# Down projection in pairs of token tiles, with seven block products for half of its inner rows

**Trace summary.** How to read it: one execution, slowest core, us unless ns; L and a number is a source line. 1 busy time by engine, 2 the same in 40 slices (tenths; PEclk the granted TensorE clock), 3 DMA queues, 4 the chain that set the end, 5 groups by cost and what they waited for, 6 DMA issues and landing times.

```text
span 3375.4 us, 55022 instructions; the slowest of 8 cores (3368.4 to 3375.4 us)
## 1 busy us (share of the span) xinstructions
PE 3175.6 (94%) x16878; PEld 1489.6 (44%) x16878; DVE 2352.4 (70%) x4512; ACT 1354.2 (40%) x1857; POOL 55.2 (2%) x65
## 2 busy tenths in 40 slices
PE   1376999999999999999999999999999999999997
PEld 0132444444444444444444444444444444444443
DVE  3576677767776776777677667777766776776674
ACT  5764334333433333343334333333433343333432
POOL 2111000000000000000000000000000000000000
PEclk9687999999999999999999999999999999999999
DMA  9786434433443344343434434443443344444433
GB/s 302 241 228 167 92 79 92 91 93 81 96 92 88 86 94 94 76 94 90 92 83 92 90 88 86 95 93 77 94 90 91 84 95 93 88 86 95 90 72 72
DMA packets 755571, 347.80 MB, mean 103 GB/s; under 512 B 719827, under 2 KB 719956, under 8 KB 752980
## 3 DMA queue, kind: packets, MB, share of 16 engines
q1 hardware_dynamic: 743556, 276.12, 37.4%
q0 software_dynamic: 11728, 68.16, 6.2%
HBM read 135.47 MB, written 33.55 MB: 50 GB/s over the span
## 4 chain that ended last, share of the span: by engine, by line
PE 88%; DMA 5%; issue 2%; DVE 2%; ACT 2%; SPq 1%; POOL 0%; DVEq 0%; ACTq 0%; POOLq 0%
PE pF L575 25%; PE pF L583 25%; PE pF L656 24%; PE pS L534 6%; PE pF L666 3%; PE pS L602 2%; PE pF L618 1%; DMA xqT<-rows_b 1%; DMA wd<-wgT 1%; ACT wide L815 1%; DMA expT<-exp 1%; DMA wd<-wdT 0%; SPq L370 0%; DMA qkraw<-qk 0%; DMA small<-wdT 0%
## 5 line engine op out<-in xcount | busy, mean ns | idle before, releaser
L575 PE MATMUL pF<-wg,xqT 128*128 128x512 fp8e4 x4032 | 956.1, 380 | 9.3 <-ACT gsb L845 9.3
L583 PE MATMUL pF<-wu,xqT 128*128 128x512 fp8e4 x4032 | 954.1, 379 | 3.6 <-DVE h_sb L1121 3.6
L656 PE MATMUL pF<-wd,hqT 128*128 128x512 fp8e4 x3968 | 948.0, 380 | 6.7 <-DMA hqT<-hq_b 6.7
L845 ACT ACTIVATE gsb<-pF,xst 128x512 f32<-128x512 f32 x510 | 350.4, 687 | 825.6 <-PE pF L575 813.9
L575 PEld LDWEIGHTS pF<-wg,xqT 128*128 128x128 bf16 x4032 | 395.0, 98 | 487.3 <-issue 13.9
L583 PEld LDWEIGHTS pF<-wu,xqT 128*128 128x128 bf16 x4032 | 384.7, 98 | 424.4 <-issue 8.5
L1121 DVE SCALAR_TENSOR_TENSOR h_sb<-pF,xst,gsb 128x512 f32<-128x512 f32 x504 | 376.7, 747 | 249.3 <-ACT gsb L845 160.6
L656 PEld LDWEIGHTS pF<-wd,hqT 128*128 128x128 bf16 x3968 | 347.7, 98 | 315.6 <-issue 9.4
L780 ACT ACTIVATE exp<-pS,nmax 128x384 bf16<-128x384 f32 (+1 forms) x512 | 278.8, 573 | 287.9 <-DVE nmax L1172 200.4
L1127 DVE TENSOR_REDUCE hst<-h_sb 128x1 f32<-128x512 f32 x512 | 345.9, 676 | 0.2 <-DVE wu L994 0.2
L1172 DVE TENSOR_REDUCE nmax<-pS 128x1 f32<-128x384 f32 (+1 forms) x512 | 281.4, 550 | 55.5 <-DVE pS L1168 1.8
(11 more groups left out here) (140 smaller groups left out, 1921.2 us busy)
## 6 DMA issues: line engine op xcount, KB each, us to landing
xb<-x SPq DMA_DIRECT2D x64, 512.0 KB, 4.0
xr<-x SPq DMA_DIRECT2D x64, 512.0 KB, 4.0
y<-xr SPq DMA_DIRECT2D x64, 512.0 KB, 3.6
wd<-wdT POOLq DMA_DIRECT2D x12, 1024.0 KB, 10.7
wide<-wgT POOLq DMA_DIRECT2D x5, 2048.0 KB, 26.9
wide<-wuT POOLq DMA_DIRECT2D x5, 2048.0 KB, 20.7
small<-wdT POOLq DMA_DIRECT2D x16, 512.0 KB, 5.2
expT<-exp SPq DMA_TRANSPOSE x512, 2.3
```

The costliest lines, as they stand in the source:

```text
L575: mm = e.matmul(out=bank(2 * n + 2), lhsT=xqT[t % 2][:, k * 128:(k + 1) * 128], rhs=wg_sb[:, k, n * 512:(n + 1) * 512], start=(k == 0), st ...
L583: mm = e.matmul(out=bank(2 * n + 3), lhsT=xqT[t % 2][:, k * 128:(k + 1) * 128], rhs=wu_sb[:, k, n * 512:(n + 1) * 512], start=(k == 0), st ...
L656: e.matmul(out=bank(nb), lhsT=hqT[:, k * 128:(k + 1) * 128], rhs=wd_sb[:, k, nb * 512:(nb + 1) * 512], start=(k == 0), stop=False)
L845: e.activation(out=g_sb[n % 2][:], in_=source, func=AF.Silu, scale=xst[t % 3][:, 25:26]).then_inc(Ss, 1)
```

**Old kernel.**

| | before |
|---|---|
| time, median of 3 runs (lowest to highest) | 3381.41 us (3378.78 to 3487.61) |
| span of the profiled execution, slowest core | 3375.4 us |
| granted TensorE clock, cores | 0.979 to 0.981 |
| TensorE busy | 3175.6 us, 94%, 16878 matmuls |
| VectorE busy | 2352.4 us, 70% |
| ScalarE busy | 1354.2 us, 40% |
| mean busy share of the DMA engines, by slices after the start | 30 to 40% |

**Reference program.**

```python
xn  = layernorm(x)                                   # x: 16 x 4096 x 1024, f32
qk, v = split(xn @ w_qkv.T)                          # 8 heads of 64; queries and keys are the same qk
out = softmax(rot(q) @ rot(k).T, masked to the window) @ v   # windows of 128, one before and one after
attn = out @ w_out.T                                 # 512 -> 1024
g   = silu(act_quant(xn) @ weight_quant(w_gate).T)   # 1024 -> 4096
u   = act_quant(xn) @ weight_quant(w_up).T           # 1024 -> 4096
ffn = act_quant(g * u) @ weight_quant(w_down).T      # 4096 -> 1024
return x + attn + ffn
```

**Patch.** The inner 4096 rows of the down projection are cut in two halves. The first 2048 rows of two tiles a and b (3 and 4, 5 and 6, up to 61 and 62) form a product of 2 x 2 blocks: a0, a1, b0, b1 (128 tokens x 1024 rows) by b11, b12, b21, b22 (1024 rows x 512 columns). It is computed with seven block products, P1 to P7, of 8 matmuls each. The other 2048 rows are computed as before (`rest`). The sums of blocks of h (s1, s2 and b0 - a0, in f16) are formed on VectorE, those of the weights (t2, t3, t4 and b12 - b11, in fp8) once on GpSimd. Products that several outputs share stay in bank 0: VectorE reads the bank, adds it to the output rows in `xr`, and TensorE goes on adding to the same bank. The down projection of tile t-2 now runs in stage t. h is quantised, decoded to f16 inside `h_sb` and transposed in three pieces in the stage of its own tile. For tiles from 4 on there is one buffer each for x and for its transposed form, in place of two. Tile 2 is done in two halves in stages 3 and 4, tile 63 alone at the end.

```diff
+        slot_of = [dict(a0=4, a1=5, b0=8, b1=9, s1=2, s2=3)]
+        for _ in range(N_PAIRS):
+            o = slot_of[-1]
+            slot_of.append(dict(a0=o["b0"], a1=o["a0"], b0=o["a1"], b1=o["s1"], s1=o["s2"], s2=o["b1"]))
+        rest16 = {"a": f16(hq_b[:, 2048:4096]), "b": f16(hqT[:, 0:2048])}
...
+        DOWN_A = ("P1", "P6", "P7", "W", "P4", "X")
+        DOWN_B = ("P5", "P2", "P3", "Z", "Y")
+        READ_A = ("P1", "P6", "P7", "W", "X")
+        READ_B = ("P5", "Z", "Y")
...
+        b11 = lambda k: wd_sb[:, k, 0:512]
+        b12 = lambda k: wd_sb[:, k, 512:1024]
+        b21 = lambda k: wd_sb[:, 8 + k, 0:512]
+        b22 = lambda k: wd_sb[:, 8 + k, 512:1024]
+        rest_l = lambda k: wd_sb[:, 16 + k, 0:512]
+        rest_r = lambda k: wd_sb[:, 16 + k, 512:1024]
...
+            e.wait_ge(Vwd, 32)
+            e.wait_ge(Vy, 2)
+            for i in range(2):
+                lo = 4 * i
+                e.tensor_tensor(out=diff3[:, lo:lo + 4, :], in0=wd_sb[:, 8 + lo:12 + lo, 512:1024],
+                                in1=wd_sb[:, lo:lo + 4, 512:1024], op=OP.subtract, saturate=False).then_inc(Pt, 1)
+            e.wait_ge(Tsim, 16)
+            e.wait_ge(Pt, 2)
...
+            def down_a(t):
+                p, tp, a = pair_of(t - 2), t - 1, t - 2
+                if p == 0:
+                    e.wait_ge(Pt, 8)
+                e.wait_ge(LdHq[0], 16 * (a + 1 - 2))
+                e.wait_ge(Ss, 8 * (t + 1))
+                run(0, piece(p, "b0"), b11, 0, 8, start=True, stop=True).then_inc(Td, 1)
+                scores(tp, 4)
+                e.wait_ge(LdHq[2], 16 * (a - 2))
+                e.wait_ge(Vp, 8 * (t + 1))
+                run(1, rest16["a"], rest_r, 0, 8, start=True)
+                scores(tp, 5)
+                e.wait_ge(Vs, 4 * p + 3)
+                e.wait_ge(Vr, read(p, "P1"))
+                run(0, piece(p, "s2"), t2, 0, 8, stop=True).then_inc(Td, 1)
+                scores(tp, 6)
+                run(1, rest16["a"], rest_r, 8, 16)
+                scores(tp, 7)
+                e.wait_ge(Vr, read(p, "P6"))
+                run(0, piece(p, "a0"), t3, 0, 8, stop=True).then_inc(Td, 1)
+                add_attention(1, a, 1).then_inc(Td, 1)
+                if t + 1 < NT:
+                    project(t + 1, 0)
+                values(tp, 0)
+                e.wait_ge(Vr, read(p, "P7"))
+                run(0, piece(p, "a1"), t4, 0, 8).then_inc(Td, 1)
+                values(tp, 1)
+                run(0, rest16["a"], rest_l, 0, 4)
+                values(tp, 2)
+                run(0, rest16["a"], rest_l, 4, 8)
+                values(tp, 3)
+                run(0, rest16["a"], rest_l, 8, 12)
+                values(tp, 4)
+                run(0, rest16["a"], rest_l, 12, 16)
+                values(tp, 5)
+                add_attention(0, a, 0).then_inc(Td, 1)
+                values(tp, 6)
+                values(tp, 7)
+                if t + 1 < NT:
+                    project(t + 1, 1)
+
+            def down_b(t):
+                p, tp, b = pair_of(t - 3), t - 1, t - 2
+                if t < NT:
+                    e.wait_ge(Ss, 8 * (t + 1))
+                else:
+                    e.wait_ge(Vr, read(p, "X"))
+                run(0, piece(p, "s1"), b12, 0, 8, start=True, stop=True).then_inc(Td, 1)
+                scores(tp, 4)
+                e.wait_ge(LdHq[1], 16 * (b - 2))
+                if t < NT:
+                    e.wait_ge(Vp, 8 * (t + 1))
+                run(1, piece(p, "b1"), b21, 0, 8, start=True).then_inc(Td, 1)
+                scores(tp, 5)
+                e.wait_ge(LdHq[2], 16 * (b - 2))
+                run(1, rest16["b"], rest_l, 0, 4)
+                e.wait_ge(Vs, 4 * p + 4)
+                e.wait_ge(Vr, read(p, "P5"))
+                run(0, piece(p, "s2"), b22, 0, 8).then_inc(Td, 1)
+                scores(tp, 6)
+                run(0, rest16["b"], rest_r, 0, 8)
+                scores(tp, 7)
+                run(0, rest16["b"], rest_r, 8, 16)
+                add_attention(0, b, 1).then_inc(Td, 1)
+                if t + 1 < NT:
+                    project(t + 1, 0)
+                values(tp, 0)
+                run(1, rest16["b"], rest_l, 4, 8)
+                values(tp, 1)
+                values(tp, 2)
+                run(1, rest16["b"], rest_l, 8, 12)
+                values(tp, 3)
+                values(tp, 4)
+                run(1, rest16["b"], rest_l, 12, 16)
+                values(tp, 5)
+                add_attention(1, b, 0).then_inc(Td, 1)
+                values(tp, 6)
+                values(tp, 7)
+                if t + 1 < NT:
+                    project(t + 1, 1)
+
+            def last_down():
+                p = N_PAIRS
+                for i in range(3):
+                    e.wait_ge(LdHq[i], 16 * (NT - 3))
+                e.wait_ge(Vr, read(p - 1, "Z"))
+                run(0, piece(p, "a0"), b11, 0, 8, start=True)
+                run(0, piece(p, "a1"), b21, 0, 8)
+                run(0, rest16["a"], rest_l, 0, 16)
+                add_attention(0, NT - 1, 0).then_inc(Tout, 1)
+                e.wait_ge(Vr, read(p - 1, "Y"))
+                run(1, piece(p, "a0"), b12, 0, 8, start=True)
+                run(1, piece(p, "a0"), b11, 0, 8)
+                run(1, piece(p, "a1"), b22, 0, 8)
+                run(1, rest16["a"], rest_r, 0, 16)
...
+                if t <= 4:
+                    for s in range(12):
+                        half_down(t - 3, shares[s] // 2, shares[s + 1] // 2)
+                        if s < 4:
+                            scores(tp, s + 4)
+                        if s >= 4:
+                            values(tp, s - 4)
                     project(t + 1, 0)
                     project(t + 1, 1)
-                output(tp)
+                    if t == 4:
+                        output(2)
+                elif t % 2:
+                    down_a(t)
+                else:
+                    down_b(t)
+            last_down()
...
+            def decode_piece(t, i):
+                e.wait_ge(Vhq, hq_count(t, i))
+                lo, hi = ((0, 1024), (1024, 2048), (2048, 4096))[i]
+                e.activation(out=decoded(i), in_=h_sb[:, lo:hi], func=AF.Identity,
                              bias=decode[:], scale=1.0).then_inc(Shq, 1)
...
-                for h in range(NH):
+                for h in range(5):
                     soften(tp, h)
+                if t < NT:
+                    decode_piece(t, 0)
+                soften(tp, 5)
+                if t < NT:
+                    decode_piece(t, 1)
+                soften(tp, 6)
+                soften(tp, 7)
+                if t < NT:
+                    decode_piece(t, 2)
+                if t + 1 < NT:
+                    swap_halves(t + 1)
...
+            def combine(p, i):
+                a, b = 3 + 2 * p, 4 + 2 * p
+                if i == 0:
+                    e.wait_ge(LdHq[0], 16 * (a - 2))
+                    e.wait_ge(LdHq[1], 16 * (a - 2))
+                    if p:
+                        e.wait_ge(Td, formed(p - 1, "P3"))
+                    else:
+                        e.wait_ge(Tout, 4)
+                    e.tensor_tensor(out=piece(p, "s1"), in0=piece(p, "a0"), in1=piece(p, "a1"),
+                                    op=OP.add).then_inc(Vs, 1)
+                elif i == 1:
+                    e.wait_ge(LdHq[0], 16 * (b - 2))
+                    e.wait_ge(Vs, 4 * p + 1)
+                    e.tensor_tensor(out=piece(p, "s2"), in0=piece(p, "s1"), in1=piece(p, "b0"),
+                                    op=OP.subtract).then_inc(Vs, 1)
+                elif i == 2:
+                    e.tensor_tensor(out=piece(p, "a0"), in0=piece(p, "b0"), in1=piece(p, "a0"),
+                                    op=OP.subtract).then_inc(Vs, 1)
+                else:
+                    e.wait_ge(LdHq[1], 16 * (b - 2))
+                    e.wait_ge(Td, formed(p, "P6"))
+                    e.wait_ge(Vs, 4 * p + 3)
+                    e.tensor_tensor(out=piece(p, "s2"), in0=piece(p, "b1"), in1=piece(p, "s2"),
+                                    op=OP.subtract).then_inc(Vs, 1)
+
+            def read_bank(p, name, bank_no, role, half):
+                t = 3 + 2 * p + role
+                cols = slice(half * 512, (half + 1) * 512)
+                e.wait_ge(Td, formed(p, name))
+                e.wait_ge(LdR[role], 16 * (3 - role + p))
+                e.wait_ge(Vr, read(p, name) - 1)
+                e.scalar_tensor_tensor(out=xr[role][:, cols], in0=bank(bank_no),
+                                       scalar=hst[t % 4][:, 11:12], in1=xr[role][:, cols],
+                                       op0=OP.mult, op1=OP.add).then_inc(Vr, 1)
...
-                            turn_queries(t)
+                            if t > 4 and t % 2:
+                                combine(pair_of(t - 2), 0)
+                            elif t > 4:
+                                combine(pair_of(t - 3), 3)
```

(121 more changed lines are left out.)

261 lines of the change are left out of this document (191 added, 70 removed).

**After the run.** New time over old: 1.1103, so slower.

| | before | after |
|---|---|---|
| time, median of 5 runs (lowest to highest) | 3381.41 us (3378.78 to 3767.37) | 3754.58 us (3747.93 to 3926.27) |
| span of the profiled execution | 3375.4 us | 3752.0 us |
| granted TensorE clock, by core | 0.979 to 0.981 | 0.943 to 0.948 |

The kernel became 11% slower: 1.1103 times the time before, 95% interval 1.1083 to 1.1122.

What follows compares the result with a forecast made beforehand. The prediction took TensorE to bound the steady state and summed -50 (fewer matmuls) + 30 (read stall) - 8 (end) + 3 (start) = -25, so 3356 us, between 3320 and 3400, with chance 0.88 for within 2%.

Steps and rivals of the forecast that it cites:

- TensorE bounds the steady state, and 232 matmuls fewer give 50 us: Steady state: TensorE busy 94% of the span; 232 fewer matmuls at 0.216 us each take 50 us off.
- VectorE has room; its read of P5, the product that opens the second stage of a pair, comes late, 1 us per pair: Down stage, second of a pair: VectorE, 70% busy, finishes the read after TensorE is ready; 30 us added in all.
- The single x and piece buffers and the denser transposes have slack by the same timeline: Buffers and transposes in the stages: the timeline before the change was taken to show slack; no cost in the sum.
- Two short stages at the start, 3 us: Start of the kernel: VectorE and the differences of weights get less cover in two short stages, costing 3 us.
- The end, 8 us off, by down work in the gaps: End: deferred down work fills gaps where the kernel before waits 5.3 us for the transpose of h; 8 us off.
- The way to the slower side: Bank reads: VectorE's in-order queue holds TensorE at several, 3 us per pair in place of 1, giving 3416 us.

**Why the prediction was wrong.**

It forecast 3356 us, 1% faster; measured were 3754.6 us, 11% slower, an outcome to which it gave a chance of 0.06. The main cause: the change moved the attention values of head 0 on TensorE to a later place, while only four buffers hold transposed weights and the transpose of head 4 needs the buffer of head 0. Before, these values came 6.1 us after the down part of a stage began, behind 25 down matmuls. After, they came 14.3 us (second stage of a pair) and 11.9 us (first stage) behind it, with 44 and 40 down matmuls, a half of the output projection and a half of the qkv projection ahead of them. The transposes of heads 4 to 7 started that much later, and the in-order queue of SyncE had two transposes of h among them. TensorE waited 173.9 us for weights between 700 and 3300 us, where it had waited 1.6 us, and ran at half clock behind many of these waits. With the values of heads 0 to 3 moved earlier and the transposes of h put behind those of the weights, and nothing else, the kernel took 3405 us in place of 3754. With the seven products undone and the new schedule kept it still took 3742 us. Below, the steady state is the 55 stages from tile 8 to tile 63.

- **TensorE bounds the steady state, and 232 matmuls fewer give 50 us.** Right in mechanism and size for the steady state. With both orders mended and the late read moved forward, the 55 stages took 49.9 us less than before, 1.8 us per pair. The whole kernel then took 3352 us, 29 us less than before, as its start was 24 us longer.
- **VectorE has room; its read of P5, the product that opens the second stage of a pair, comes late, 1 us per pair.** The mechanism is right. VectorE's busy time grew by 189 us, 3.2 us per tile of the pairs, near the 3 us estimated. TensorE waits for this read once in each second stage, and for none of the reads of P1, P6 and P7. In the stage shown it was ready 4.8 us after the last up run, where 5.0 was forecast, and went on at 6.2 us, as forecast. The size was 1.5 us (34.2 us in 23 waits in the changed kernel). With both orders mended, reading P5 ahead of the scalar chain took the kernel from 1.0056 to 0.9872 times the time before.
- **"The single x and piece buffers and the denser transposes have slack by the same timeline."** This is the step that failed: it put at nothing what cost some 350 us. The time line of before shows seven weight transposes in 10.2 us, and TensorE there frees the buffer of head 0 6.1 us into the down part. That freedom was a property of an order that the diff changes; here the buffer came free 14.3 and 11.9 us into it, and the queue itself waited up to 8.1 us for the values (294.7 us in 47 waits between 700 and 3300 us). Counting issue times on the queue (15 transposes of 1.2 us in some 22 us) finds room; following the wait of the fifth transpose back to `values(tp, 0)` in the new order finds none.
- **The clock was taken as given.** It was 0.98 before and 0.943 to 0.948 after. One stage shows 0.52 over 5.4 us behind four waits of 0.7 to 1.6 us. The pairs took 109.7 us, 13.7 us longer than the 96.1 us that 97.8 less 1.7 would be; 9.0 us of it are waits for weights and reads. Most of the other 5 us is matmuls at half clock: the granted clock of the stages gives some 265 us at half clock over the 55 stages, an estimate, and so a loss of at most 132 us, 4.8 us per pair. With the two transposes of h alone put behind those of the weights, the clock was back at 1.00 in 48 of the 55 stages, and these became 219 us shorter, of which the waits were 124 us.
- **Two short stages at the start, 3 us.** This term too was too small. It was 41 us to tile 8. Of these 14.5 us went with the two mended orders; with the seven products and the weight differences gone as well the start took 615.7 us, 12.5 us less again. What makes up the other 14 us is open. One wait of 6.2 us in the changed kernel is for VectorE, held behind GpSimd's weight differences (below).
- **The end, 8 us off, by down work in the gaps.** It became 7 us longer, 91.3 against 84.1 us; with both orders mended it was 85.2 us. Filling the gaps was worth nothing there.
- **The way to the slower side** was named as VectorE's queue, 3416 us. The time did go that way, but the cause was the queue of SyncE, and the loss, 373 us, was over ten times the 35 us it allowed over the time before.

**What to carry to other kernels.**

When a diff moves work of one engine, list for each ring of buffers who frees its oldest entry and where that stands in the new order; a timeline of the old order cannot show the slack of the new one. An in-order DMA queue passes such a delay to all that stands behind the blocked entry, so the transfers with the nearest consumer go first. A saving of matmuls on a saturated TensorE was worth its full pitch in the steady state (1.8 us per pair for eight fewer of 128 down matmuls; the whole kernel took 3352 us against 3389 us with eight products), but only once a partial result that another engine had to read was read ahead of that engine's longer chain: with that read late it took 3405 us.

**What the runs showed of the hardware.**

GpSimd's elementwise operations stop some of VectorE's. While GpSimd formed the differences of the fp8 weights (3.8 us each), time line after, POOL and then VectorE:

```profile
360.47 7.60 POOL L636 TENSOR_TENSOR diff<-wd 128x2048 fp8e4<-128x2048 fp8e4 x2 [61.96 <-DVE xr L1565]
368.22 7.61 POOL L642 TENSOR_TENSOR qodd<-diff,wd 128x2048 fp8e4<-128x2048 fp8e4 x2
```

```profile
364.41 3.68 DVE L1352 TENSOR_TENSOR xst<-xst 128x2 f32<-128x2 f32 x1
368.20 0.17 DVE L1355 TENSOR_SCALAR xst<-xst 128x2 f32<-128x2 f32 x1
368.48 3.60 DVE L1358 TENSOR_TENSOR xst<-xst 128x2 f32<-128x2 f32 x1
372.25 4.13 DVE L1366 TENSOR_SCALAR rows_b<-xb,xst 128x1024 bf16<-128x1024 f32 x1 [0.18 <-DVE xst L1358]
```

The same operations at the same place in the kernel with eight products, where GpSimd forms no differences:

```profile
370.56 0.16 DVE L1316 TENSOR_TENSOR xst<-xst 128x2 f32<-128x2 f32 x1
370.83 0.17 DVE L1319 TENSOR_SCALAR xst<-xst 128x2 f32<-128x2 f32 x1
...
371.44 0.81 DVE L1330 TENSOR_SCALAR rows_b<-xb,xst 128x1024 bf16<-128x1024 f32 x1 [0.18 <-DVE xst L1322]
```

Products of two columns by two columns, 0.16 us without GpSimd, took 3.68 and 3.60 us with it, each until a GpSimd operation ended; the scaling of 1024 columns took 4.13 us in place of 0.81. The operation on two columns with one tensor input (0.17 us) did not change. TensorE then waited 6.2 us for a product of VectorE. The Trainium skill, "SBUF — State Buffer", section "SBUF: two separate sides", has the port pair that the two engines share as an exclusive lock, held for a whole instruction, which a VectorE operation with two SBUF inputs also needs while GpSimd reads SBUF. The rows of the two-column products agree.

A clock at half rate followed waits of which none was longer than 1.6 us (0.65, 1.53, 1.59 and 1.01 us within 8 us). Single waits of about 1.5 us, one in each second stage, left it at its upper level: with both orders mended, where they are nearly the only waits, the granted clock was 1.00 in each of the 55 stages.
